# Second attention: the shift behind the last maximum, one GpSimd step held for it, and the first keys and last queries moved

## The edit

GpSimd's subtraction of step 9 of groups 0 to 2 waits for the next group's shift. VectorE does that shift at the end of step 9, ahead of the side work of that step, and no longer at the start of step 10. The first keys' matmuls stand ahead of TensorE's wait for the queries' high half; the other keys, queries and the values move up by one turn. The third query group goes to bank 0, the last one to the side work's bank; its low half is made after the first shift and the values, and the scores wait for each group's low half.

```diff
-        KBANK, QBANK, VBANK = (0, 1, OT + 1), (2, OT, SIDE, 0), (OT + 1, OT)
-        side.begin(ctx, psum[:, SIDE, :], id16, id32, (s_v, TT))
+        KBANK, QBANK, VBANK = (0, 1, OT + 1), (2, OT, 0, SIDE), (OT + 1, OT)
+        side.begin(ctx, psum[:, SIDE, :], id16, id32, (s_qlo, G))
...
             for e in range(NE):
-                n, buf = L.rows(e % T), e % NP
+                (g, t), n, buf = divmod(e, T), L.rows(e % T), e % NP
                 pool.wait_ge(s_exp, e + 1)
+                if t == TS - 1 and g + 1 < G:
+                    pool.wait_ge(s_m, g + 2)
...
-                if k >= 7 and (k - 7) % 3 == 0:
+                if k in (7, 10):
                     queries(1 + (k - 7) // 3)
             shift(0)
             for t in range(TT):
                 values(t)
+            queries(G - 1)
             for e in range(NE):
                 g, t = divmod(e, T)
-                if t == TS and g + 1 < G:
-                    shift(g + 1)
                 take([turn for turn in plan[e] if turn[0] != "A"])
                 take([turn for turn in plan[e - 1] if turn[0] == "A"])
+                if t == TS - 1 and g + 1 < G:
+                    shift(g + 1)
                 side.on_dve(dve, e)
...
                     pe.wait_ge(s_shc, g + 1)
+                    pe.wait_ge(s_qlo, g + 1)
...
             queries(query_ops[:each])
-            pe.wait_ge(s_qhi, 1)
...
+            keys(key_ops[:per])
+            pe.wait_ge(s_qhi, 1)
             pe.wait_ge(late.s_low, len(late.tiles))
-            spread = L.NKT + len(rest) // per
+            spread = L.NKT - 1 + len(rest) // per
...
-                if k < L.NKT:
-                    keys(key_ops[k * per:(k + 1) * per])
+                if k < L.NKT - 1:
+                    keys(key_ops[(k + 1) * per:(k + 2) * per])
                 elif k < spread:
-                    queries(rest[(k - L.NKT) * per:(k - L.NKT + 1) * per])
+                    at = (k - L.NKT + 1) * per
+                    queries(rest[at:at + per])
...
-            pe.wait_ge(s_qlo, G)
+            pe.wait_ge(s_qlo, G - 1)
```

## What the kernel has to compute

```python
# latents: 256 tokens of the batch (128 own), context: 1601; 16 heads of 96, 4 key heads (groups)
hidden = concat([context, latents])              # 1857 keys
q = latents @ Wq.T; k = hidden @ Wk.T; v = hidden @ Wv.T
attn = softmax(q @ k.T / sqrt(96))
out = (attn @ v) @ Wo.T
# next: an int8 feed-forward, with Wg, Wu, Wd quantized row by row
```

## The kernel as it stood

| | us |
|---|---|
| time, median of 3 runs | 412.4 (411.38 to 413.84) |
| the profiled execution | 411.25 |
| its span, slowest core | 409.2 |
| TensorE busy (matmul) | 377.8 (92%) |
| VectorE busy | 288.8 (71%) |
| ScalarE busy | 257.1 (63%) |
| GpSimd busy | 222.2 (54%) |
| granted TensorE clock, 280 to 298 us | 1.00 |
| granted TensorE clock, 298 to 308 us | 0.83 |
| granted TensorE clock, 308 to 385 us | 1.00 |

### Profiler output for the unedited kernel

One profiled execution on the slowest core, in us unless ns is written; L12 is line 12 of the kernel. 1 busy time (PEld: TensorE's weight loads), 2 busy tenths in 40 slices (PEclk: granted clock), 3 DMA queues, 4 the chain that ended last, 5 costly groups with the idle time before them and its releaser, 6 DMA issues. The chain is left out here.

```text
span 409.2 us, 8258 instructions; the slowest of 8 cores (405.6 to 409.3 us)
## 1 busy us (share of the span) xinstructions
PE 377.8 (92%) x3317; PEld 191.6 (47%) x3317; DVE 288.8 (71%) x460; ACT 257.1 (63%) x390; POOL 222.2 (54%) x261
## 2 busy tenths in 40 slices
PE   5789989999999999999998998899989999999895
PEld 2444723233323333333334555764656666667443
DVE  3669787978798878784015646698968999970374
ACT  2755267876777677777763213446768897998142
POOL 4006034976966577654131395624757987898020
PEclk9899999999999999999999999999989999999999
DMA  7976862011120112200001226400213323302500
GB/s 203 313 137 160 123 182 57 2 54 50 42 63 27 37 42 64 65 29 2 2 0 54 53 77 201 136 2 2 69 53 104 103 76 118 103 2 57 135 2 26
DMA packets 15793, 31.01 MB, mean 76 GB/s; under 512 B 2095, under 2 KB 5449, under 8 KB 15721
## 3 DMA queue, kind: packets, MB, share of 16 engines
q1 hardware_dynamic: 15755, 30.48, 27.1%
HBM read 28.86 MB, written 1.62 MB: 74 GB/s over the span
## 5 line engine op out<-in xcount | busy, mean ns | idle before, releaser
L584 DVE TENSOR_REDUCE a_mpart<-a_ps 128x2 f32<-128x1024 f32 x96 | 113.7, 1221 | 17.9 <-PE a_ps L746 16.7
L496 ACT ACTIVATE a_p<-a_ps 128x1024 f32<-128x1024 f32 (+1 forms) x104 | 104.7, 1022 | 32.5 <-PE a_ps L773 30.8
L1470 POOL TENSOR_TENSOR loan<-loan 128x512 f16<-128x512 f32 (+1 forms) x60 | 71.2, 1198 | 29.1 <-ACT loan L1555 28.6
L787 PE MATMUL a_ps<-a_p,a_v 128*32 128x256 f32 (+1 forms) x832 | 66.2, 391 | 0.2 <-ACT a_p L496 0.2
L1750 PE MATMUL a_ps<-a_q,a_k 98*128 98x512 f16 (+1 forms) x180 | 50.1, 387 | 0.2
L1609 DVE TENSOR_REDUCE a_mpart<-a_ps 128x1 f32<-128x512 f32 (+1 forms) x64 | 38.5, 634 | 10.3 <-PE a_ps L1727 9.7
L1554 ACT ACTIVATE loan<-a_ps 128x512 f32<-128x512 f32 (+1 forms) x60 | 36.6, 610 | 13.1 <-PE a_ps L1750 12.4
L1766 PEld LDWEIGHTS a_ps<-a_v,loan 128*128 128x128 f16 (+1 forms) x480 | 37.3, 98 | 15.8 <-ACT a_wo L1544 2.0
L1766 PE MATMUL a_ps<-a_v,loan 128*128 128x194 f16 (+1 forms) x480 | 41.1, 229 | 1.1 <-ACT a_wo L1544 0.6
L773 PE MATMUL a_ps<-a_q,a_k 64*128 64x512 f16 (+1 forms) x208 | 40.7, 388 | 0.9 <-ACT a_p L496 0.8
L746 PE MATMUL a_ps<-a_k,a_q 64*128 64x512 f16 (+1 forms) x224 | 33.8, 334 | 4.2 <-ACT a_p L496 3.2
(11 more groups left out here) (250 smaller groups left out, 616.4 us busy)
## 6 DMA issues: line engine op xcount, KB each, us to landing
a_k<-in_ctxT SPq DMA_DIRECT2D x4, 800.5 KB, 14.2
a_aT<-in_wq SPq DMA_DIRECT2D x12, 256.0 KB, 2.7
a_stage<-in_wo SPq DMA_DIRECT2D x12, 256.0 KB, 2.6
f_raw<-in_Wd SPq DMA_DIRECT2D x4, 688.0 KB, 5.6
f_raw<-in_Wg SPq DMA_DIRECT2D x5, 512.0 KB, 3.4
f_raw<-in_Wu SPq DMA_DIRECT2D x5, 512.0 KB, 3.6
a_v<-in_wq SPq DMA_DIRECT2D x2, 512.0 KB, 13.4
a_v<-in_wo SPq DMA_DIRECT2D x1, 1024.0 KB, 7.8
```

The costliest lines, as they stand in the source:

```text
L496: act.activation(p_buf[0:n, e % NP, :, :], psum[0:n, bank:bank + 2, :], ACT.Exp, scale=float(HD) ** -0.5).then_inc(s_exp, 1)
L584: ins = dve.tensor_reduce(parts[:, :, m], psum[:, bank:bank + 2, 0:ln], AX, ALU.max)
L787: ins = pe.matmul(oT[row:row + VW, :], v_all[0:n, t, s * NG + g, :], p_buf[0:n, e % NP, s, r * QL:(r + 1) * QL], start=t == 0, stop=t == T ...
L1470: pool.tensor_tensor(p16[0:n, buf, 1, :], p32[0:n, buf, :], p16[0:n, buf, 0, :], ALU.subtract).then_inc(s_plo, 1)
```

## Forecast, written ahead of the run

The prediction took TensorE, 92% busy, to bound the second attention. Opening 0, first transition -1.3, later waits +5, clock +2 and VectorE -0.7 summed to plus 5: 417.4 us, range 412.6 to 421.5.

## Measured

The edit cost 2.2% of the run time.

The changed kernel takes 420.98 us (median of 4 runs, 419.97 to 421.31); the kernel before takes 413.12 us over the same runs. The ratio is 1.0216, with a 95% interval of 1.0183 to 1.0248: slower by about 8 us. Ratios and their intervals leave out executions in which one die ran at a lower clock: one with the old opening (459.79 us) and one of the kernel before beside the experiments (426.30 us). The profiled execution has a span of 418.8 us on its slowest core, core 1.

A forecast was written before the change was run, and what follows sets the result against it.

The forecast's parts named there:

- The price of 2.5 us for each: Second and third transition: TensorE's transposes wait 3 us for GpSimd's rounding, less 0.5 for the shift; plus 5 together.
- the clock term: Second and third transition: the clock may fall after TensorE's waits as at the first; plus 2 us for both.
- the first transition's gain of 1.3 us: First transition: shift some 2 us earlier, 0.5 us from the wait and probably something from the clock; minus 1.3.
- the opening at about nothing: Opening: early keys fill TensorE's 1.43 us wait, but the third query group waits about 1.4; 0, plus or minus 1.
- 0.7 us given back by VectorE running ahead: Second and third transition: VectorE runs ahead while TensorE waits and gives back perhaps 0.7 us.
- The way to a faster kernel: Opening and transitions: GpSimd's held step is never awaited, all those waits are saved, 407 us; faster given 0.12.

## Looking back

### Why the prediction was right on the mechanism and too small on the sum

The main cause is GpSimd's wait for the next group's shift ahead of one subtraction in each of the first three groups (the hold). Without that one wait, the rest of the change takes 412.8 us, 0.3% over the kernel before; with it, 421.0 us, 2.2% over.

Right: the way in which the hold costs. The prediction said that in the second and third transition GpSimd's rounding of the next layer's weights would queue behind the held subtraction and end near 328.9 us, 2.05 us behind the shift, and that TensorE's transposes would wait 3 us for it. In the trace the rounding ends at 329.00, 1.96 us behind the shift, and the transposes wait 2.74 us, in both transitions; with the rounding put ahead of the held subtraction, that wait is gone and the kernel takes 415.3 us. That the clock times agree so closely is in part luck: this core began the attention 0.54 us earlier than the one that the forecast was read from, and its opening took 1.8 us longer; the distance from the shift does not hang on that. The price of 2.5 us for each, after the shift's own wait, was right too: with the hold and the moved shift alone, the opening as it was before, a core that kept full clock lost 2.44 and 2.63 us there. The Trainium skill, "PSUM — Partial Sum Buffer", section "Engine vs sequencer instructions", says that GpSimd's queue is strictly first in, first out; the trace agrees, as the rounding started 0.02 us ahead of the subtraction's recorded end (327.18 + 1.15) and not in the 3.90 us for which GpSimd stood idle ahead of it, though the scale that it multiplies by had been ready since 323.51.

Wrong in size, and the step that failed: the clock term. The prediction gave the fallen clock 2 us for the second and third transition together, and nothing in the opening. On the slowest core of the changed kernel these two transitions took 8.94 us longer than on a core of the kernel before that kept full clock; 5.07 of it is what the same waits cost at full clock (2.44 + 2.63 with the old opening), so the clock took 3.87. In its opening the clock took another 1.3 (31.92 us, against 30.63 where the clock stayed up). Behind the second transition's 2.74 us wait it fell to 0.57 of full speed on average over 8 us, so that eight value matmuls took 1.18 us where they took 0.68, which puts it at the lower of TensorE's two levels (1.2 GHz, against 2.4) for most of the stretch. The changed kernel shows the price within one execution: the third transition took 26.84 to 27.04 us on the three cores where the granted clock was 1.00 over it, and 29.08 to 29.42 on the five where it was 0.91. With the old opening, the slowest core took 148.97 us for the attention and a core that stayed at full clock 144.17, so 4.80 us for the clock; some 1 us of that is a fall behind the first transition, which three cores of the kernel before had too (139.79 - 138.73 = 1.06 us on its slowest).

Wrong: the first transition's gain of 1.3 us, from a shorter wait and a clock that falls less. Its wait for the shift did go, and the three shift operations fell to 0.17 us each (the last had taken 1.07 beside GpSimd), but the values' second pass then waited 2.00 us for the held subtraction, more than the prediction allowed. The stretch took 22.91 us against 22.84. Without the hold it was hardly better, 22.71: there the transposes waited 1.80 us for VectorE's rounding, which the shift had overtaken. Nor did the clock stay up: from 298 to 308 us it was 0.83 on four cores of the changed kernel, against three before. That fall was also overpriced, at 1.7 us: in the kernel before, the stretch behind this transition takes 26.70 us with it and 25.70 without.

Wrong in part: the opening at about nothing. The prediction's reason held, TensorE waits for the keys' low half in front of the query group that took over their bank, but for 2.10 us and not about 1.4. The opening takes 0.55 us more where the clock stays up, and 1.6 to 2.2 where it falls behind that wait. With the third and fourth query group put back in their old banks it takes 30.1 us, as before the change, and the early keys alone save nothing, as TensorE then waits for VectorE's reductions.

Wrong: 0.7 us given back by VectorE running ahead. The stretch behind the third transition took 35.71 to 36.24 us on the eight cores of the changed kernel, against 35.71 to 35.73 before: none became shorter.

The way to a faster kernel, a hold that is never awaited, was not open: GpSimd stood idle for 4.37 us at the first transition and 3.90 at the second and third.

Left open by the times is how much of the 0.3% that stays without the hold is the opening's: the kernel without the hold and with the old banks takes 411.8 us, 1 us less, but the two intervals overlap. The trace points there: without the hold the stretches behind the first transition take 25.70, 24.41 and 35.72 us at full clock, as in the kernel before, and only the opening is longer.

### What to carry to other kernels

A wait put on an in-order queue holds everything behind it: before adding one, list what the engine does next and who needs that, and put first whatever another engine is due to take up. A short wait of TensorE can have two prices, the wait and the matmuls behind it at the lower clock, and here, on the slowest core, the second was three quarters of the first (3.87 us beside 5.07). And when a wait is taken away by swapping two operations on one engine, look at who needs the one that was overtaken: at the first transition the wait only changed its name.

### What was not expected of the hardware

The same program with the same wait kept or lost its clock by core: with the hold and the old opening, TensorE idled 2.73 to 2.74 us twice on each core, and the mean granted clock of the eight cores came out between 0.979 and 1.000. So, with a fall behind the first transition that the kernel before has on some cores too, one change cost 5.4 us on one core and 10.2 on another (148.97 - 138.73), and the slowest core sets the time.

VectorE's two small shift operations grow from 0.17 us to as much as 1.16 us when GpSimd's subtraction is running, while the reduction ahead of them takes 0.16 to 0.17 us either way. The Trainium skill, "SBUF — State Buffer", section "Who interferes with whom", says that VectorE's operation of a tensor with scalars can contend with GpSimd in its two-port modes, that one with two inputs from SBUF contends with a GpSimd instruction that reads SBUF, and that a reduction never contends on trn2. The trace agrees, as the first two kinds grew and the reduction did not; which mode the first ran in it does not show.
